# Product-network scoring kernel: the last 128 batches gathered as two small units of 32-batch feature groups

**Profile.** The page is one execution under the profiler, slowest core; times in us unless marked ns, Lnnn a source line. Parts: engine busy times, 40 slices in busy tenths (PEclk is TensorE's granted clock), DMA queues, the critical chain, the costliest instruction groups (busy, mean ns, idle before and its releaser), DMA issues.

```text
span 540.7 us, 10740 instructions
## 1 busy us (share of the span) xinstructions
PE 358.4 (66%) x3654; PEld 311.2 (58%) x3654; DVE 178.5 (33%) x630; ACT 171.2 (32%) x580; POOL 391.0 (72%) x421
## 2 busy tenths in 40 slices
PE   1798777774746758397574958747396675629646
PEld 0597666663635648286463847646385564628535
DVE  3501516161612316151140614305061241605224
ACT  1201625151513305061241514215161341505124
POOL 6777777777777777777777777777777777777730
PEclk9999978785865756557685585768558675855878
DMA  8222222222221222222222222222212222121210
GB/s 164 26 29 27 29 28 28 29 28 28 28 27 29 28 29 27 28 28 29 27 29 28 27 26 28 28 27 29 27 27 27 28 28 26 28 27 29 28 15 2
DMA packets 20840, 16.36 MB, mean 30 GB/s; under 512 B 12514, under 2 KB 14178, under 8 KB 20786
## 3 DMA queue, kind: packets, MB, share of 16 engines
q0 software_dynamic: 13216, 13.56, 19.6%
q1 hardware_dynamic: 6912, 2.05, 1.9%
q10 hardware_dynamic: 658, 0.07, 0.1%
HBM read 15.64 MB, written 0.01 MB: 29 GB/s over the span
## 4 chain that ended last, share of the span: by engine, by line
POOL 71%; issue 23%; DVE 2%; PE 2%; DMA 1%; POOLq 0%; ACT 0%; DVEq 0%
POOL emb L204 71%; DVE pairs L334 1%; PE sums L307 1%; POOL lent L204 1%; DMA emb<-in_L_rec_tables_dram,idx_row 0%; DMA idx_raw<-in_r_inputs_dram 0%; PE head L269 0%; PE turned L260 0%; POOLq L69 0%; PE gram L295 0%; PE head L313 0%; DVE square L446 0%; ACT lp L376 0%; PE sums L318 0%; DVE xt L324 0%
## 5 line engine op out<-in xcount | busy, mean ns | idle before, releaser
L204 POOL DMA_INDIRECT emb<-in_L_rec_tables_dram,idx_row x410 | 387.2, 944 | 126.8 <-issue 124.7
L334 ACT COPY pairs<-gram 26x56 f32<-26x56 f32 (+1 forms) x512 | 122.7, 240 | 65.2 <-PE gram L295 58.2
L334 DVE COPY pairs<-gram 26x56 f32<-26x56 f32 (+1 forms) x512 | 127.7, 249 | 38.0 <-PE gram L295 29.8
L295 PE MATMUL gram<-xt 64*128 64x104 f32 x1024 | 102.5, 367 | 31.9 <-DVE pairs L334 24.0
L260 PE MATMUL turned<-ident,emb 128*128 128x128 f32 x205 | 52.3, 391 | 105.8 <-DMA emb<-in_L_rec_tables_dram,idx_row 90.6
L295 PEld LDWEIGHTS gram<-xt 64*128 64x128 f32 x1024 | 92.6, 269 | 42.2 <-ACT pairs L334 30.3
L269 PE MATMUL head<-xt,fold 64*32 64x64 f32 x1664 | 101.1, 287 | 0.0
L260 PEld LDWEIGHTS turned<-ident,emb 128*128 128x128 f32 x205 | 32.1, 191 | 115.9 <-DMA emb<-in_L_rec_tables_dram,idx_row 101.8
L269 PEld LDWEIGHTS head<-xt,fold 64*32 64x32 f32 x1664 | 89.3, 146 | 13.5 <-issue 13.5
L324 ACT COPY xt<-turned 128x512 f32<-128x512 f32 x32 | 32.7, 1021 | 189.2 <-PE turned L260 189.2
L324 DVE COPY xt<-turned 128x512 f32<-128x512 f32 (+1 forms) x32 | 22.2, 695 | 207.9 <-PE turned L260 207.9
(11 more groups left out here) (39 smaller groups left out, 50.1 us busy)
## 6 DMA issues: line engine op xcount, KB each, us to landing
emb<-in_L_rec_tables_dram,idx_row POOLq DMA_INDIRECT x410
lent<-in_L_rec_tables_dram SPq DMA_DIRECT2D x384, 0.2 KB
lin_sb<-in_L_rec_lin_w_dram SPq DMA_DIRECT2D x1, 1664.0 KB, 8.8
idx_raw<-in_r_inputs_dram SPq DMA_DIRECT2D x4, 48.8 KB, 7.3
w_sb<-in_L_rec_w_dram ACTq DMA_DIRECT2D x1, 64.0 KB
lent<-in_L_rec_tables_dram,idx_row POOLq DMA_INDIRECT x3
inner_sb<-in_L_rec_inner_w_dram SPq DMA_DIRECT2D x1, 26.0 KB, 2.6
idx_raw<-in_r_inputs_dram SPq DMA_DIRECT2D x1, 6.5 KB, 2.1
```

The source lines that it names most:

```text
L204: nc.gpsimd.indirect_dma_start(dst, None, table_rows, bass.IndirectOffsetOnAxis(ap=idx_row[:, t, h, c:c + 1], axis=0)).then_inc(gathered[s ...
L295: last = nc.tensor.matmul(gram[n % GRAMS][:, h, g * K:(g + 1) * K], xt[s][rows, b0:b0 + QUAD, :].rearrange("p b f -> p (b f)"), xt[s][rows ...
L334: last = copy(dst[:, :, first:first + STEP_B - j:QUAD, :], src[j * SLOTS:j * SLOTS + F, :, :, j, l * Q:l * Q + nf])
```

**Starting point.**

| what | value |
|---|---|
| median of three runs | 544.3 us |
| profiled execution, its own time | 542.46 us |
| its span | 540.7 us |
| TensorE busy | 358.4 us (66%), 3654 matmuls |
| VectorE, ScalarE busy | 178.5 us (33%), 171.2 us (32%) |
| GpSimd busy | 391.0 us (72%), 421 instructions |
| mean granted TensorE clock | 0.718 of full speed |
| DMA traffic | 16.36 MB, mean 30 GB/s |

**Task.**

```python
# inputs (2048, 26) indices; tables (26, 12500, 64); OUT = 256; all float32
emb  = tables[arange(26)[None, :], inputs]              # (2048, 26, 64)
lz   = emb.reshape(B, 26 * 64) @ lin_w + lin_b          # (2048, 256)
delta = einsum('bfe,of->boe', emb, inner_w)
lp   = sqrt(sum(delta * delta, axis=-1))                # (2048, 256)
h    = relu(concat([lz, lp], axis=1) @ w1 + b1)         # (2048, 32)
out  = sigmoid(h @ w2 + b2)                             # (2048, 1)
```

**Patch.** Tiles 0 to 14 stay as they are, except that the tiles with a lent gather are 4, 7 and 10. The last 128 batches become two units of 64. In a unit a chunk holds four features of 32 batches, so a unit has six full chunks, gathered on GpSimd by two indirect gathers each, and a seventh chunk with two features (64 rows, two halves), which SyncE loads row by row. A unit has two Gram steps instead of four. The sums over the pairs, the square root and the hidden layer run once, after the second unit. The indices of the last 128 batches come by four loads of their own, and SyncE begins its row loads after these are turned into rows.

```diff
...
-    LENT = (4, 8, 12)
-    AHEAD = 8
-    LENT_C, LENT_H = FH - 1, 1
-
-    def landed(t, k):
-
-        return sum(16 * (2 * len(BLOCKS[k]) - (k == len(BLOCKS) - 1 and v in LENT)) for v in range(t % BUF, t + 1, BUF))
     BUF = 2
     HALF_F = BANK // HID
+    SB = 32
+    SHORT_C, SHORT_P = 6, P // 2
+    SMALL_BLOCKS = [(SHORT_C, 0), (1, 2), (3, 4), (5,)]
+    FULL = TILES - 1
+    FINAL = FULL + 1
+    FIRST_STEP = [u * STEPS for u in range(FULL + 1)] + [FULL * STEPS + SB // STEP_B, (FULL + 1) * STEPS]
+    LENT = (4, 7, 10)
+    LENT_C, LENT_H = FH - 1, 1
+    AHEAD = 8
+
+    def is_small(u):
+        return u >= FULL
+
+    def blocks(u):
+        return SMALL_BLOCKS if is_small(u) else BLOCKS
+
+    def half(u):
+        return SB if is_small(u) else HB
+
+    def is_lent(u, c, h):
+        return c == SHORT_C if is_small(u) else u in LENT and (c, h) == (LENT_C, LENT_H)
+
+    def landed(u, k):
+
+        return sum(16 * sum(not is_lent(v, c, h) for c in blocks(v)[k] for h in range(2))
+                   for v in range(u % BUF, u + 1, BUF))
...
+    small_dram = r_inputs.rearrange("(g b t) f -> b t g f", b=SB, t=TILES)
...
+            for fq in range(4):
+                sp.dma_start(small_raw[fq * SB:(fq + 1) * SB, :, 0:F],
+                             small_dram[:, FULL, :, :]).then_inc(small_idx_loaded, 16)
+
+            def lend(places, loaded):
+                for first in range(0, len(places), AHEAD):
+                    group = places[first:first + AHEAD]
+                    rows = [sp.value_load(row) for row, _ in group]
+                    for row, (_, dst) in zip(rows, group):
+                        sp.dma_start(dst, table_rows[bass.ds(row, 1), :]).then_inc(loaded, 16)
+
+            sp.wait_ge(rows_ready, 3)
             for i, t in enumerate(LENT):
-                for p0 in range(0, P, AHEAD):
-                    rows = [sp.value_load(idx_row[p:p + 1, t, LENT_H, LENT_C:LENT_C + 1])
-                            for p in range(p0, p0 + AHEAD)]
-                    for p, row in enumerate(rows, p0):
-                        sp.dma_start(lent[i][p:p + 1, LENT_H, :],
-                                     table_rows[bass.ds(row, 1), :]).then_inc(lent_loaded[i], 16)
+                lend([(idx_row[p:p + 1, t, LENT_H, LENT_C:LENT_C + 1], lent[i][p:p + 1, LENT_H, :])
+                      for p in range(P)], lent_loaded[i])
+            for i in range(2):
+                lend([(small_row[p:p + 1, 2 * i + h, SHORT_C:SHORT_C + 1], short[i][p:p + 1, h, :])
+                      for h in range(2) for p in range(SHORT_P)], short_loaded[i])
...
+            for fq in range(4):
+                nc.gpsimd.iota(small_no[fq * SB:(fq + 1) * SB, :, :], [[0, 4], [4, SHORT_C + 1]], base=fq,
+                               channel_multiplier=0).then_inc(feat_ready, 1)
+            pool.wait_ge(feat_ready, 6)
...
-            for t in range(TILES):
-                s = t % BUF
-                if t < 2:
-                    pool.wait_ge(rows_ready, t + 1)
-                if t >= BUF:
-                    pool.wait_ge(tile_turned, (t - BUF + 1) * NB)
-                for k, chunks in enumerate(BLOCKS):
+            for u in range(FINAL + 1):
+                s = u % BUF
+                if u < 2:
+                    pool.wait_ge(rows_ready, u + 1)
+                if u == FULL:
+                    pool.wait_ge(rows_ready, 3)
+                if u >= BUF:
+                    pool.wait_ge(tile_turned, (u - BUF + 1) * NB)
+                for k, chunks in enumerate(blocks(u)):
                     for c in chunks:
                         for h in range(2):
-                            if t in LENT and (c, h) == (LENT_C, LENT_H):
+                            if is_lent(u, c, h):
                                 continue
-                            dst = lent[LENT.index(t)][:, h, :] if t in LENT and c == LENT_C else emb[s][:, c, h, :]
+                            idx = (small_row[:, (u - FULL) * 2 + h, c:c + 1] if is_small(u)
+                                   else idx_row[:, u, h, c:c + 1])
+                            dst = lent[LENT.index(u)] if u in LENT and c == LENT_C else emb[s][:, c, :, :]
                             nc.gpsimd.indirect_dma_start(
-                                dst, None, table_rows,
-                                bass.IndirectOffsetOnAxis(ap=idx_row[:, t, h, c:c + 1], axis=0)
-                            ).then_inc(gathered[s][k], 16)
+                                dst[:, h, :], None, table_rows,
+                                bass.IndirectOffsetOnAxis(ap=idx, axis=0)).then_inc(gathered[s][k], 16)
+
+        def in_half(x, t, h):
+
+            if is_small(t):
+                return x.rearrange("p (v h b) -> p h v b", v=2, h=2)[:, h, :, :]
+            return x[:, h * HB:(h + 1) * HB]
...
-            def turn(t, k):
-                s, n = t % BUF, t * NB + k
-                pe.wait_ge(gathered[s][k], landed(t, k))
-                if t in LENT and LENT_C in BLOCKS[k]:
-                    pe.wait_ge(lent_loaded[LENT.index(t)], P * 16)
+            def turn(u, k):
+                s, n = u % BUF, u * NB + k
+                pe.wait_ge(gathered[s][k], landed(u, k))
                 if n >= 1:
                     pe.wait_ge(xt_kept[(k - 1) % 2], (n - 1) // 2 + 1)
-                for i, c in enumerate(BLOCKS[k]):
-                    src = lent[LENT.index(t)] if t in LENT and c == LENT_C else emb[s][:, c, :, :]
-                    last = nc.tensor.transpose(turned[:, i * P:(i + 1) * P],
-                                               src[:, :, :].rearrange("p h e -> p (h e)"), ident[:, :])
+                if u in LENT and LENT_C in blocks(u)[k]:
+                    pe.wait_ge(lent_loaded[LENT.index(u)], P * 16)
+                if is_small(u) and SHORT_C in blocks(u)[k]:
+                    pe.wait_ge(short_loaded[u - FULL], 2 * SHORT_P * 16)
+                for i, c in enumerate(blocks(u)[k]):
+                    if is_small(u) and c == SHORT_C:
+                        rows, src = SHORT_P, short[u - FULL][:, :, :]
+                    elif u in LENT and c == LENT_C:
+                        rows, src = P, lent[LENT.index(u)][:, :, :]
+                    else:
+                        rows, src = P, emb[s][:, c, :, :]
+                    last = nc.tensor.transpose(turned[:, i * P:i * P + rows], src.rearrange("p h e -> p (h e)"),
+                                               ident[0:rows, 0:rows])
                 last.then_inc(tile_turned, 1)
 
-            def linear(t, k):
-                s = t % BUF
-                for f in [u * FH + c for c in BLOCKS[k] for u in range(2)]:
+            def linear(u, k):
+                s, hb = u % BUF, half(u)
+                b0 = SB if u == FINAL else 0
+                if is_small(u):
+                    features = [c * 4 + fq for c in blocks(u)[k] for fq in range(2 if c == SHORT_C else 4)]
+                else:
+                    features = [fh * FH + c for c in blocks(u)[k] for fh in range(2)]
+                for f in features:
                     for h in range(2):
                         rows = slice(h * E, (h + 1) * E)
-                        nc.tensor.matmul(head[h][0:HID, 0:HB], fold[rows, f, :], xt[s][rows, :, f],
-                                         start=(f == 0), stop=False)
-
-            pe.wait_ge(pads_zero, 2)
-            pe.wait_ge(fold_kept[0], 1)
-            pe.wait_ge(fold_kept[1], 1)
-            pe.wait_ge(ww_ready, Q)
-            pe.wait_ge(bias_ready, 1)
-            for t in range(TILES):
-                s = t % BUF
-                turn(t, 0)
-                turn(t, 1)
-                linear(t, 0)
-                turn(t, 2)
-                linear(t, 1)
-                turn(t, 3)
-                pe.wait_ge(xt_kept[1], (t + 1) * NB // 2)
-                for step in range(STEPS):
-                    n = t * STEPS + step
+                        nc.tensor.matmul(head[h][0:HID, b0:b0 + hb], fold[rows, f, :], xt[s][rows, 0:hb, f],
+                                         start=(k == 0 and f == features[0] and u < FINAL), stop=False)
+
+            def products(u):
+                s = u % BUF
+                turn(u, 1)
+                linear(u, 0)
+                turn(u, 2)
+                linear(u, 1)
+                turn(u, 3)
+                pe.wait_ge(xt_kept[1], (u + 1) * NB // 2)
+                for step in range(half(u) // STEP_B):
+                    n = FIRST_STEP[u] + step
...
+            def finish(t):
...
+            for u in range(FINAL + 1):
+                turn(u, 0)
+                products(u)
+                if u != FULL:
+                    finish(min(u, FULL))
+
+        def keep_turned(copy, u, k):
+            s, chunks = u % BUF, blocks(u)[k]
+            c0, n = chunks[0], len(chunks)
+            if not is_small(u):
+                dst = xt[s][:, :, 0:F].rearrange("p b (v c) -> p c v b", v=2)
```

(157 more changed lines are left out.)

**Predicted.** GpSimd's consecutive gathers were taken to set the time; 1.5 us from fewer gathers plus 4.2 us from fewer Gram steps made 5.7 us, 544.3 to 538.6 us, 8 in 10 between 536.0 and 542.0.

**Outcome.** Faster: a run takes 0.7% less time than it did.

The changed kernel took 541.01 us (median of five runs, 538.48 to 541.52) beside 543.96 us for the kernel before: a ratio of 0.993, 95% interval 0.9905 to 0.9955. Measured twice more beside the experiments it came to 0.9946 (0.9925 to 0.9967) and 0.9948 (0.9929 to 0.9967). It is about 3 us faster. The profiled execution took 538.48 us, its span 536.6 us, 4.1 us less than the span before.

The account below looks back on a forecast made before the run.

Parts of the forecast that it names:

- two gathers fewer on GpSimd: GpSimd's gathers: 411 instead of 413, at 1.25 us apiece 2.5 us, of which 1.5 us was counted as gain.
- backlog behind tile 14: Units after tile 14: it finishes at about 507.4, first unit's copies end near 517.4; only 1.5 of 2.5 us counted.
- two Gram steps less behind the last gather: Kernel's tail: last unit has two Gram steps instead of four, at 2.1 us of pair copies each, gaining 4.2 us.
- joint finish: End of the kernel, behind the last pair copies: claimed to stay as it was.
- the second unit's Gram products at 521.3 us: Second unit: blocks turned only from 516 on, so Gram products start near 521.3 us instead of 522.8.
- strongest way to slower: SyncE's 640 row loads at 0.80 us each end at 535, second unit 21 us late, about 559 us; slower 0.09.
- The setup: Kernel start: four more loads and a few small VectorE operations; GpSimd's first tiles were thought not to wait for them.

**Why the prediction was right in its direction and range, and where its sum was too large.**

The prediction gave 538.6 us (536.0 to 542.0), 5.7 us faster; the measured median is 541.01 us, 3.0 us faster. It had two gains: two gathers fewer on GpSimd, of whose 2.5 us it counted 1.5 because of a backlog behind tile 14, and two Gram steps less behind the last gather, 4.2 us. The second gain came as forecast; the first was worth about nothing.

1. *The shorter last unit.* Right. The pair copies at the end took 4.22 us, not 8.47 us, and the joint finish behind them stayed at 8.1 us. This is the main cause of the measured gain: only half the pair copies lie behind the last transposes. The 4.1 us between the profiled spans (540.7 and 536.6) are 4.25 us of copies, 0.6 us by which the last Gram products start earlier and 0.1 us in the finish, less 0.8 us by which the first copy comes later behind these products. With the split but all short chunks back on GpSimd, 415 gathers instead of the 413 of the kernel before, the kernel was still 0.29% faster than before (542.37 us for 543.92; 0.17 to 0.40%). Whole tiles with five lent gathers, the same 411 gathers without the split, gave 0.23% (542.64 us; 0.12 to 0.34%).

2. *The two gathers fewer.* This is the term that was mis-sized: "I count 1.5 of the 2.5 us". The prediction saw that the first small unit must wait for tile 14's finish and the second for the first, and from this backlog it set the second unit's Gram products at 521.3 us, where the kernel before had 522.79. They came at 522.19, 0.6 us gained, and even that goes with the clock: in two other profiled executions of the changed kernel, in which tile 14's first Gram step ran at the low clock, they came at 522.99 and 523.41 us, later than in the kernel before. So the backlog alone set this start; the prediction made it 0.9 to 2.1 us too short, and booked what was left as a share of the gathers' 2.5 us, which counted for nothing. Up to tile 14 both kernels issue 387 gathers on GpSimd, and the third block of tile 14, the last one for whose gathers TensorE waits, is transposed at 486.82 us after 486.55 us before; the two gathers saved lie behind that. The second unit's gathers don't count: left out, all twelve, the kernel took 541.39 us beside 541.23 us with them, though GpSimd was done 15 us earlier. Of TensorE's idle time from 505 to 530 us in the changed kernel, none is behind a gather; the view of its waits (engine, operation, what it waited for: us in total, times, longest) has only copies of ScalarE and VectorE and the finish:

```profile
PE turned L320 <- ACT xt L402: 1.6, 2, 0.9
PE sums L368 <- DVE pairs L414: 1.2, 1, 1.2
PE gram L354 <- DVE xt L400: 0.9, 2, 0.5
PE sums L378 <- DVE hid L553: 0.6, 1, 0.6
```

A gather ahead of that block does count. With two gathers of tile 8 left out, tile 14's last gather and the second unit's Gram products both came about 2.5 us earlier than in an execution of the changed kernel with the same clock in tile 14's first Gram step, and the fastest run took 535.62 us, where the changed kernel's fastest of 17 took 538.48. With part of tile 14's Gram work left out, the median fell from 541.79 to 540.03 us; the intervals overlap and the fastest runs are alike (539.33 and 539.08 us), but in the trace the Gram products came 1.4 us sooner behind tile 14's last gather.

3. *The clock.* The sum had no term for it. The mean granted clock, a share of 2.4 GHz, of four stretches of the first profiled execution of the changed kernel (538.48 us):

```profile
core 0: us, PE busy (x) PEld busy (x) DVE busy (x) ACT busy (x) POOL busy (x), PEclk, DMA share, GB/s
484.00:506.00 22.00, 14.53 (x178) 12.80 (x178) 9.26 (x36) 9.10 (x34) 16.77 (x18) 0.79 0.14 29
506.00:517.00 11.00, 9.87 (x147) 8.17 (x147) 4.24 (x16) 4.41 (x17) 8.26 (x10) 0.54 0.12 27
517.00:529.00 12.00, 9.41 (x145) 7.76 (x145) 5.67 (x21) 5.43 (x22) 0.46 (x1) 0.57 0.03 6
529.00:537.00 8.00, 4.02 (x37) 3.58 (x36) 0.89 (x3) 1.88 (x3) 0.00 (x0) 1.00 0.02 3
```

and of another one (541.10 us):

```profile
484.00:506.00 22.00, 17.18 (x169) 15.34 (x169) 8.82 (x34) 9.14 (x34) 16.82 (x18) 0.59 0.15 29
506.00:517.00 11.00, 9.21 (x131) 7.59 (x133) 3.58 (x13) 3.31 (x13) 8.26 (x10) 0.63 0.14 28
517.00:529.00 12.00, 10.27 (x172) 8.40 (x167) 6.13 (x24) 6.10 (x24) 0.38 (x1) 0.50 0.02 5
529.00:537.00 8.00, 5.61 (x38) 5.29 (x38) 1.58 (x6) 2.21 (x5) 0.00 (x0) 0.76 0.01 2
```

The stretch of tile 14 (484 to 506 us) had 0.79 in the one and 0.59 in the other. The two small units run mostly at the low level, 1.2 GHz (0.50 to 0.63), though TensorE's rows cover 10 of the 11 us from 506 to 517 in the first. At the low level 2.1 us pass from the start of the Gram products to the first copy (granted 0.50), where the last tile of the kernel before had 1.26 us at the high level (granted 1.00): 0.8 us lost. With the 0.9 us by which the Gram products came later than 521.3 us, that takes 5.7 to about 4, near the 4.1 us between the profiled spans. Here the chain runs on TensorE and the copies behind it for the last 50 us, so the level in tile 14's first Gram step (1.26 or 2.16 us to the first copy), in its sum over the pairs (3.36 or 3.62 us) and in the last sum (3.36 us, or 4.75 us where part of it is at the low level) goes into the end. The two executions differ by 2.6 us in time, and by 2.7 us in span, 0.9 + 0.3 + 1.4 us of it in these rows. The median lies 2.5 us above the first profiled execution, 1.5 us in the kernel before, and this takes the 4.0 us between the profiled executions (542.46 and 538.48 us) down to the 3.0 us of the medians. The Trainium skill, "TensorE: Matmul & The Clock Gate", Part 1, "What's actually happening", says that "the default state is throttled, and activity releases the throttle". The traces agree in part: both levels occur in the same rows from one execution to the next, but the low level also holds through 506 to 517 us, where TensorE is hardly idle. What decides the level in an execution was not found. One median stays unexplained: with only the second unit's last two gathers left out the kernel took 539.16 us, five of six runs below 540 us, as five of the changed kernel's 17 are. The changed kernel did not run beside it. Its fastest run (538.57 us) is no faster than the changed kernel's (538.48), its profiled span (537.6 us) ends no earlier, and leaving out all twelve gathers gave nothing, so a chance mix of clocks is the likely reason, which no run shows directly.

4. *SyncE's rows.* The prediction's strongest way to slower, that SyncE's 640 row loads end late, didn't come true: the pace stayed at 0.74 to 0.75 us a row and the last load ended at 499.1 us, 17 us before its use.

5. *The setup.* The prediction thought that GpSimd's first tiles don't wait for the four added loads and the small VectorE operations. GpSimd's first gather started at 4.20 us instead of 4.07, so the additions cost 0.1 us there.

**What to carry to other kernels.**

When the end of a kernel is shortened by smaller last pieces, follow the chain back from the end again: the pieces are done only after the last large one, and the engine that set the time before may leave the path (here GpSimd from 484 us on). Work taken from that engine counts only up to the piece where the chain leaves it; behind that, what is left to shorten is what the last large piece does after its input lands (here Gram steps, sum and finish, from 486.8 to 506.3 us), though the one trial of this brought 1.4 us in its trace and no gain clear of the noise. A tail made of TensorE's work also takes on the spread of the granted clock, so judge it by several runs and by two traces, not by the best one.

**What was not expected of the hardware.**

The low clock held through some 10 us of TensorE rows with hardly a gap (0.54 granted from 506 to 517 us, 9.87 us busy), and on to 527 us; it rose where TensorE began to wait for the last pair copies (0.85 from 527 to 528 us, with 0.42 us busy), and stayed up in the finish (1.00 from 529 us, with 4.02 of 8 us busy). In the kernel with the short chunks back on GpSimd, a 64-row gather took 0.906 us and a 128-row one 0.944 us, so half the rows saved 0.04 us.
